# Four graph layers in one kernel: the split of the state moves from GpSimd to ScalarE and VectorE, with other loads and other stage orders

**Profiler page.** How to read it: one execution, slowest core, us unless ns; L and a number is a source line. 1 busy time by engine, 2 the same in 40 slices (tenths; PEclk the granted TensorE clock), 3 DMA queues, 4 the chain that set the end, 5 groups by cost and what they waited for, 6 DMA issues and landing times.

```text
span 161.3 us, 3156 instructions; the slowest of 8 cores (157.9 to 161.3 us)
## 1 busy us (share of the span) xinstructions
PE 142.1 (88%) x1094; PEld 133.2 (83%) x1094; DVE 122.1 (76%) x423; ACT 82.9 (51%) x192; POOL 50.6 (31%) x79
## 2 busy tenths in 40 slices
PE   7557579999999999989998997899999999999830
PEld 7356469989998899888987987599999999989830
DVE  0357598989878986978999999984566229938993
ACT  3250236653555628627377994286722428359710
POOL 0006553485423470525244003300012310160642
PEclk9978999999999999999999999999999999999998
DMA  4989600000000000000000000000000000000003
GB/s 134 178 233 273 248 8 4 2 0 0 6 0 0 0 4 0 2 0 4 2 0 0 0 4 0 0 6 0 0 4 0 0 0 4 0 4 0 4 0 130
DMA packets 2832, 5.06 MB, mean 31 GB/s; under 512 B 256, under 2 KB 1792, under 8 KB 2688
## 3 DMA queue, kind: packets, MB, share of 16 engines
q1 hardware_dynamic: 2816, 4.86, 10.6%
HBM read 4.33 MB, written 0.52 MB: 30 GB/s over the span
## 4 chain that ended last, share of the span: by engine, by line
PE 48%; DVE 29%; DMA 8%; issue 5%; POOL 3%; ACT 2%; SPq 2%; POOLq 1%; DVEq 0%; ACTq 0%
PE bank L431 13%; DMA x_all<-x_nat 8%; PE bank L254 7%; PE bank L420 5%; PE bank L250 4%; PE bank L352 4%; PE bank L251 4%; PE bank L297 3%; PE bank L295 3%; DVE hT L844 3%; DVE stats L871 3%; DVE work L831 2%; PE bank L396 2%; PE bank L358 2%; POOL rstd L1149 2%
## 5 line engine op out<-in xcount | busy, mean ns | idle before, releaser
L1138 POOL TENSOR_TENSOR hT_hi<-hT,unit 128x256 fp32r<-128x256 f32 x20 | 13.3, 669 | 45.5 <-DVE hT L844 31.0
L295 PE MATMUL bank<-adjT_hi,hN_hi 128*128 128x256 f32 x78 | 22.7, 314 | 5.2 <-DVE adjT_lo L720 3.1
L1149 POOL TENSOR_TENSOR rstd<-var_eps,minus_half 128x2 f32<-128x2 f32 x16 | 11.5, 725 | 49.7 <-DVE var_eps L887 37.9
L431 PE MATMUL bank<-lifted,adjT 128*128 128x130 f32 x192 | 23.3, 275 | 0.0
L431 PEld LDWEIGHTS bank<-lifted,adjT 128*128 128x128 f32 x192 | 22.4, 191 | 0.0
L297 PE MATMUL bank<-adjT_lo,hN_hi 128*128 128x256 f32 x78 | 20.9, 291 | 0.0
L295 PEld LDWEIGHTS bank<-adjT_hi,hN_hi 128*128 128x128 f32 x78 | 15.6, 200 | 6.2 <-issue 3.7
L250 PE MATMUL bank<-mT_hi,w_hi 128*128 128x256 f32 x60 | 18.7, 313 | 1.1 <-DVE w_lo L720 1.1
L251 PE MATMUL bank<-mT_hi,w_lo 128*128 128x256 f32 x60 | 16.8, 282 | 0.0
L254 PE MATMUL bank<-mT_lo,w_hi 128*128 128x256 f32 x60 | 16.2, 284 | 0.0
L1142 POOL TENSOR_TENSOR hT_lo<-hT,hT_hi 128x256 fp32r<-128x256 f32 x20 | 15.8, 797 | 0.9
(11 more groups left out here) (143 smaller groups left out, 352.8 us busy)
## 6 DMA issues: line engine op xcount, KB each, us to landing
adjT<-adj_tr SPq DMA_DIRECT2D x4, 256.0 KB, 6.7
mask<-adj_nat SPq DMA_DIRECT2D x1, 1024.0 KB, 12.1
x_all<-x_nat SPq DMA_DIRECT2D x2, 256.0 KB, 7.9
hT<-x_tr SPq DMA_DIRECT2D x2, 256.0 KB, 9.8
temp<-temp_pack SPq DMA_DIRECT2D x1, 512.0 KB, 11.0
out<-x_all SPq DMA_DIRECT2D x4, 128.0 KB, 1.8
temp<-temp_pack SPq DMA_DIRECT2D x1, 384.0 KB, 10.9
keep<-keep_pack SPq DMA_DIRECT2D x1, 260.5 KB, 8.8
```

The lines of the kernel that those rows point to most:

```text
L295: mm(messages_in(g, a), hN_hi[g][:, j, :], adjT_hi[:, j, half(a)], start=(j == 0), stop=False, skip_group_check=True)
L431: last = mm(cheb_rows(g, power, b)[:, t, :], adjT[:, j, tile(b * HT + t)], lifted[g][:, nth, j, :], start=False, stop=(j == NT - 1), skip_ ...
L1138: tt(hT_hi[g][:, half(a)], hT[g][:, half(a)], unit[:, :].to_broadcast([P, H]), ALU.mult).then_inc(h_hi_ready[g], 1)
L1149: tt(rstd[i][g][:, tiles], var_eps[i][g][:, tiles], minus_half[:, tiles], ALU.pow).then_inc(rstd_ready[g], 1)
```

**Timings so far.**

| what | value |
|---|---|
| time, median of 3 (range) | 163.12 us (162.71 to 163.57) |
| profiled execution, span of the slowest core | 161.3 us (cores 157.9 to 161.3) |
| TensorE busy (matmul) | 142.1 us, 88% |
| VectorE busy | 122.1 us, 76% |
| ScalarE busy | 82.9 us, 51% |
| GpSimd busy | 50.6 us, 31% |
| chain that ended last | PE 48%, DVE 29%, DMA 8%, issue 5%, POOL 3%, ACT 2% |
| hT_hi by GpSimd (L1138), mean of 20 | 669 ns |
| hT_lo by GpSimd (L1142), mean of 20 | 797 ns |
| VectorE L837, L844, L831, L825, mean of 20 each | 534, 518, 490, 484 ns |
| VectorE hN_lo from PSUM (L720), mean of 16 | 414 ns |
| bytes read, DMA packets under 2 KB | 4.33 MB, 1792 of 2832 |

**Task.**

```python
# x: (16, 512, 128), adj: (512, 512); layernorm over the last axis
def gated(h):                      # 5 steps
    m = einsum('nm,bmd->bnd', adj, h); av = concat([m, m])
    u3 = h @ u3_w.T + u3_b
    z = sigmoid(av @ w3_w.T + w3_b + u3)
    r = sigmoid(av @ w4_w.T + w4_b + u3)
    hv = tanh(av @ w5_w.T + w5_b + (r * h @ u5_w.T + u5_b))
    return (1 - z) * h + z * hv
x = layernorm(x + gated^5(x))
x = layernorm(x + elu(softmax(mask(leaky(e_src + e_dst))) @ (x @ W)))      # attention
x = layernorm(x + sum_k (adj^k x) @ (weight_k))                            # k = 0..3
x = layernorm(x + sigmoid(softmax(leaky(norm(p_i + q_j) * adj + adj), axis=1) @ x))
```

**Change tried.** The high part of hT moves from GpSimd to ScalarE and the low part to VectorE; so do the sums and the centring of the Chebyshev weights, the diagonal of the mask, and the shares, all to VectorE, while the copies of the folded weights go from VectorE to ScalarE. GpSimd keeps one memset and the powers (root, pair_root). The turned x is no longer loaded: TensorE turns x_all into PSUM, ScalarE copies it. The adjacency is stored by halves of columns, so that each partition's piece of one load is 2 KB instead of two of 1 KB. The identity, u3, u5 and the biases are loaded first, by ScalarE's queue; the weights of the attention come in loads of their own. The written order of stages of every engine is another one.

```diff
-            for q in range(4):
-                tiles, nodes_to = slice(q % 2 * HT, (q % 2 + 1) * HT), half(q // 2)
-                sp.dma_start(adjT[:, tiles, nodes_to], adj_tr[:, tiles, nodes_to]).then_inc(adjT_loaded[q], 16)
-            sp.dma_start(hT[0][:, :], x_tr[:, 0, :]).then_inc(xT_loaded[0], 16)
-            sp.dma_start(keep[:, :], keep_pack).then_inc(keep_loaded, 16)
+            sp.dma_start(adjT[:, 0, 0:HT, :], adj_tr[:, 0, 0:HT, :]).then_inc(adjT_loaded[0], 16)
+            sp.dma_start(adjT[:, 0, HT:NT, :], adj_tr[:, 0, HT:NT, :]).then_inc(adjT_loaded[1], 16)
...
             sp.dma_start(temp[:, 0:gates_end], temp_pack[:, 0:gates_end]).then_inc(gates_loaded, 16)
             sp.dma_start(x_all[:, 1:2], x_nat[:, 1:2]).then_inc(x_loaded[1], 16)
-            sp.dma_start(hT[1][:, :], x_tr[:, 1, :]).then_inc(xT_loaded[1], 16)
+            sp.dma_start(late[:, :], late_pack).then_inc(late_loaded, 16)
+            sp.dma_start(w_ext[:, 0:D], w_gat).then_inc(gat_loaded, 16)
...
+            def start_turn(g, a):            # TensorE
+                pe.wait_ge(x_loaded[g], 16)
+                if not g:
+                    pe.wait_ge(keep_loaded, 16)
+                if g and a:
+                    pe.wait_ge(folded_copied, 1)
+                for t in range(HT):
+                    last = nc.tensor.transpose(turned_in(g, a)[:, tile(t)], x_all[:, g, a * HT + t, :], ident)
+                last.then_inc(x_turned[g], 1)
...
+            def issue_loads():               # ScalarE
+                act.dma_start(keep[:, :], keep_pack).then_inc(keep_loaded, 16)
+            def start_high(g, a):
+                act.wait_ge(x_turned[g], a + 1)
+                copy(hT_hi[g][:, half(a)], turned_in(g, a)).then_inc(h_hi_ready[g], 1)
+            def start_whole(g, a):
+                act.wait_ge(x_turned[g], a + 1)
+                copy(hT[g][:, half(a)], turned_in(g, a)).then_inc(x_copied[g], 1)
+            def state_high(g, step, a):
+                act.wait_ge(h_ready[g], at(step - 1, a))
+                copy(hT_hi[g][:, half(a)], hT[g][:, half(a)]).then_inc(h_hi_ready[g], 1)
...
+            def start_low(g, a):             # VectorE
+                dve.wait_ge(h_hi_ready[g], at(0, a))
+                rest(hT_lo[g][:, half(a)], turned_in(g, a), hT_hi[g][:, half(a)]).then_inc(h_lo_ready[g], 1)
+            def state_low(g, step, a):
+                dve.wait_ge(h_hi_ready[g], at(step, a))
+                rest(hT_lo[g][:, half(a)], hT[g][:, half(a)], hT_hi[g][:, half(a)]).then_inc(h_lo_ready[g], 1)
...
+            def share(g, j):
+                dve.wait_ge(column_inv_ready[g], j + 1)
+                dve.wait_ge(normal_ready[2][g], j // HT + 1)
+                ts(shareN[g][:, j, :], x3N[g][:, j, :], col_inv[g][:, j:j + 1], None, ALU.mult).then_inc(
+                    shares_ready[g], 1)
...
-            def state_high(g, step, a):      # GpSimd
-                tt(hT_hi[g][:, half(a)], hT[g][:, half(a)], unit[:, :].to_broadcast([P, H]), ALU.mult).then_inc(h_hi_ready[g], 1)
-            def state_low(g, step, a):
-                tt(hT_lo[g][:, half(a)], hT[g][:, half(a)], hT_hi[g][:, half(a)].bitcast(F32), ALU.subtract).then_inc(
-                    h_lo_ready[g], 1)
-                    (pair_root, 0), (root, 1, 2, 0), (root, 1, 2, 1), (share, 0, 0), (share, 0, 1), (pair_root, 1),
-                    (share, 0, 2), (share, 0, 3), (share, 1, 0), (share, 1, 1), (share, 1, 2), (share, 1, 3),
+                    (pair_root, 0), (root, 1, 2, 0), (root, 1, 2, 1), (pair_root, 1), (root, 0, 3, 0),
```

More of the change, by code:

```diff
@@ L18, with build @@
 LOWEST = -3.0e38
-KEEP = dict(u3T=(0, 128), ident=(128, 256), a_src=(256, 257), a_dst=(257, 258), a_i=(258, 259), a_j=(259, 260),
-            w3_b=(260, 261), u3_b=(261, 262), w4_b=(262, 263), w5_b=(263, 264), u5_b=(264, 265), w_gatT=(265, 393), u5T=(393, 521))
-TEMP = dict(w4T=(0, 256), w3T=(256, 512), w5T=(512, 768), w_gat=(768, 896), cheb=(896, 1792))
+KEEP = dict(ident=(0, 128), u3T=(128, 256), w3_b=(256, 257), u3_b=(257, 258), w4_b=(258, 259), w5_b=(259, 260),
+            u5_b=(260, 261), u5T=(261, 389))
+LATE = dict(a_src=(0, 1), a_dst=(1, 2), a_i=(2, 3), a_j=(3, 4), w_gatT=(4, 132))
+TEMP = dict(w4T=(0, 256), w5T=(256, 512), w3T=(512, 768), cheb=(768, 1664))
 def at(step, half):
     return 2 * step + half + 1
-def build(nc, x_nat, x_tr, adj_nat, adj_tr, keep_pack, temp_pack, out):
+def build(nc, x_nat, adj_nat, adj_tr, keep_pack, late_pack, temp_pack, w_gat, out):
     _, G, NT, D = x_nat.shape
@@ L60, in build @@
         x_all = wide("x_all", [G, NT, D])
-        adjT = wide("adjT", [NT, N])
-        adjT_hi, adjT_lo = wide("adjT_hi", [NT, N], F32R), wide("adjT_lo", [NT, N], F32R)
+        adjT = wide("adjT", [2, NT, H])
+        adjT_hi, adjT_lo = wide("adjT_hi", [2, NT, H], F32R), wide("adjT_lo", [2, NT, H], F32R)
         mask = wide("mask", [NT, N])
         keep, temp = wide("keep", [KEEP["u5T"][1]]), wide("temp", [TEMP["cheb"][1]])
+        late = wide("late", [LATE["w_gatT"][1]])
         k = {n: keep[:, a:b] for n, (a, b) in KEEP.items()}
+        k.update({n: late[:, a:b] for n, (a, b) in LATE.items()})
         w = {n: temp[:, a:b] for n, (a, b) in TEMP.items()}
@@ L270, in fold @@
                 pe.wait_ge(keep_loaded, 16)
+                pe.wait_ge(late_loaded, 16)
                 psum = gate[1][1]
                 mm(psum[:, 0:P], k["w_gatT"], k["a_dst"].to_broadcast([P, P]), start=True, stop=True)
-                mm(psum[:, P:P + 2], k["w_gatT"], keep[:, KEEP["a_src"][0]:KEEP["a_dst"][1]], start=True, stop=True)
+                mm(psum[:, P:P + 2], k["w_gatT"], late[:, LATE["a_src"][0]:LATE["a_dst"][1]], start=True, stop=True)
                 nc.tensor.transpose(psum[:, 2 * P:3 * P], k["a_i"].to_broadcast([P, P]), ident)
@@ L283, in message_high @@
                     for j in range(HT):
-                        mm(messages_in(g, a), x_all[:, g, j, :], adjT[:, j, half(a)], start=(j == 0), stop=False,
+                        mm(messages_in(g, a), x_all[:, g, j, :], adjT[:, a, j, :], start=(j == 0), stop=False,
                            skip_group_check=True)
@@ L294, in message_high @@
                 for j in range(part * HT, (part + 1) * HT):
-                    mm(messages_in(g, a), hN_hi[g][:, j, :], adjT_hi[:, j, half(a)], start=(j == 0), stop=False,
+                    mm(messages_in(g, a), hN_hi[g][:, j, :], adjT_hi[:, a, j, :], start=(j == 0), stop=False,
                        skip_group_check=True)
-                    mm(messages_in(g, a), hN_hi[g][:, j, :], adjT_lo[:, j, half(a)], start=False, stop=False,
+                    mm(messages_in(g, a), hN_hi[g][:, j, :], adjT_lo[:, a, j, :], start=False, stop=False,
                        skip_group_check=True)
@@ L356, in to_natural @@
                 pe.wait_ge(h_ready[g], at(step, a))
+                if not step:
+                    pe.wait_ge(x_copied[g], a + 1)
                 for t in range(HT):
@@ L376, in project @@
                 pe.wait_ge(folded_copied, 1)
-                pe.wait_ge(x_copied[g], a + 1)
+                if not g:
+                    pe.wait_ge(gat_loaded, 16)
+                pe.wait_ge(x_copied[g], 2 + a + 1)
                 for t in range(a * HT, (a + 1) * HT):
@@ new lines, in _ @@
+                    (message_high, 0, 0, 0, 1), (message_low, 0, 0, 0, 1), (state_part, 0, 0, 0),
+                    (message_high, 0, 0, 1, 0), (message_low, 0, 0, 1, 0), (message_high, 0, 0, 1, 1),
+                    (message_low, 0, 0, 1, 1), (state_part, 0, 0, 1), (r_high, 0, 0, 0), (r_low, 0, 0, 0),
+                    (r_high, 0, 0, 1), (fold,), (r_low, 0, 0, 1), (candidate_part, 0, 0, 1),
+                    (candidate_part, 0, 0, 0), (candidate_state, 0, 0, 0), (z_sum, 0, 0, 0), (z_sum, 0, 0, 1),
@@ new lines, in _ @@
+                    (to_natural, 0, 0, 0), (to_natural, 0, 0, 1), (z_sum, 1, 0, 0), (z_sum, 1, 0, 1),
+                    (candidate_state, 1, 0, 0), (message_high, 0, 1, 0, 0), (candidate_part, 1, 0, 1),
+                    (candidate_state, 1, 0, 1), (message_high, 0, 1, 0, 1), (message_high, 0, 1, 1, 0),
+                    (message_low, 0, 1, 1, 0), (message_high, 0, 1, 1, 1), (message_low, 0, 1, 0, 0),
+                    (message_low, 0, 1, 0, 1), (message_low, 0, 1, 1, 1), (state_part, 0, 1, 0),
@@ new lines, in _ @@
+                    (z_sum, 0, 2, 1), (candidate_part, 0, 2, 1), (candidate_state, 0, 2, 1),
+                    (message_high, 1, 2, 1, 0), (message_low, 1, 2, 1, 0), (message_high, 1, 2, 0, 0),
+                    (message_low, 1, 2, 0, 0), (message_high, 1, 2, 0, 1), (message_low, 1, 2, 0, 1),
+                    (to_natural, 0, 2, 0), (to_natural, 0, 2, 1), (message_high, 1, 2, 1, 1),
+                    (message_low, 1, 2, 1, 1), (message_high, 0, 3, 0, 0), (message_low, 0, 3, 0, 0),
+                    (message_high, 0, 3, 0, 1), (message_low, 0, 3, 0, 1), (message_high, 0, 3, 1, 0),
```

(91 more changed lines are left out.)

448 lines of the change are left out of this document (213 added, 235 removed).

**Forecast.** Loads bound the start, VectorE and TensorE in turns the recurrence, TensorE alone 104 to 140 us, then a tail; 163.1 - 3 - 1.5 - 0.5 = 158 us, range 153.5 to 162.8 us.

**Effect.** Run time went down by 3.2%.

| | before | after |
|---|---|---|
| time, median of 4 (range) | 162.92 us (162.64 to 163.57) | 157.38 us (156.53 to 157.79) |
| ratio, 95% interval | | 0.968 (0.964 to 0.972) |
| spans of the cores, profiled execution | 157.9 to 161.3 us | 152.1 to 155.3 us |
| TensorE, VectorE, ScalarE, GpSimd busy | 142.1, 122.1, 82.9, 50.6 us | 138.4, 117.5, 90.1, 13.1 us |

A forecast was written before the change was run, and what follows sets the result against it.

The forecast's parts named there:

- The loads: At the start: 512 KB less in the queue, gate weights and x first, transposes added back; counted as 3 us gained.
- VectorE: In the recurrence: shorter single steps on the path with GpSimd idle, though VectorE's load hardly falls; counted as 1.5 us gained.
- the four gate lines: VectorE's table lines of 534, 518, 490 and 484 ns in the recurrence, forecast to fall to 410 ns, returning 7.7 us.
- The full stretch of TensorE: From 104 to 140 us TensorE is full and its work stays the same; counted as nothing gained.
- The tail: At the end: GpSimd no longer holds the second graph's root behind shares, but VectorE takes them; counted as 0.5 us gained.
- The way to the other side: VectorE does not speed up with GpSimd idle; its added 9 us land partly where it is full: about 166 us; slower 0.17.

The follow-up runs named there:

- run 32: Not a label ("run" is a verb here): the changed kernel with GpSimd also doing 32 operations that nobody reads; 161.94 us.

**Why the prediction's total held and three of its terms did not.**

The forecast was 158.0 us, the sum of 3 us from the loads at the start, 1.5 us from VectorE running beside an idle GpSimd, and 0.5 us in the tail; 157.38 was measured. The total held by luck: an oversized term and an undersized one made up for each other. In steps from the kernel before, the last state update moved by +0.8 us with the new stage orders alone, by -4.5 when GpSimd's work was taken off it as well, and by -1.0 with the new loads.

**The main cause.** The kernel became 5.5 us faster because GpSimd stopped running beside VectorE in the recurrence. VectorE's operations with both inputs in SBUF took 484 to 534 ns on average before and 420 to 422 ns after, at unchanged size. With the changed kernel as it is, but GpSimd made to run 32 operations that nobody reads, the time rose by 4.6 us to 161.94. That GpSimd's split was itself slow, 0.67 and 0.80 us an operation, is not the cause: on all eight cores of the kernel before, every low half lay finished at least 0.48 us before TensorE took it up. Moving the split of steps 1 to 4 from GpSimd to ScalarE and VectorE in the old kernel, with its old loads and orders, gave a ratio of 0.981, 3.0 us at the last state update; putting GpSimd's early work (first split, Chebyshev weights, diagonal) back into the changed kernel cost 2.5 us there, nearly all of it in the first step, and putting the split of steps 1 to 4 back cost 1.9.

**The loads: 3 us forecast, 1.0 us measured.** The forecast took 512 KB out of the load queue, 2 to 3 us at 178 to 273 GB/s, and counted that as time off the path. This is the step that failed. With the turned x loaded again, 1 KB pieces and the old place of the constants, all state updates came 1.0 us later, and the time could not be told from that of the changed kernel; the pieces alone did nothing. On the profiled cores the weight sums of the gates began at 15.1 us before and at 14.9 after, so hardly any of those bytes had held up the first step. That ScalarE waited 5.55 us for the second graph's x was read as the pace of the loads. The changed kernel copies that x later still, at 18.05 us, and is 2.8 us ahead at that graph's first update.

**VectorE: 1.5 us forecast, about 4.5 us measured.** The mechanism was the right one: VectorE's operations are slow beside GpSimd, 0.42 us against 1.15 in the row that the forecast read. (That row's 0.42 us is not time without GpSimd: it began 0.07 us before a GpSimd operation and ran beside it unharmed. Not every operation is lengthened.) The forecast then gave back 7.7 us for the four gate lines and added the low halves, sums, mask and shares, so that VectorE's load would hardly fall; by its own terms it would rise by 1.5 us. It fell from 122.1 to 117.5, as operations outside the four lines grew shorter too: the mask's of 128x512 went from 755 to 420 ns.

```profile
L817 DVE TENSOR_SCALAR mask<-mask 128x512 f32<-128x512 f32 x4 | 3.0, 755 | 0.0
```

```profile
L884 DVE TENSOR_SCALAR mask<-mask 128x512 f32<-128x512 f32 x4 | 1.7, 420 | 0.0
```

The step that failed is to price the gain by that balance. What counts is how late the operations end that others wait for. VectorE's share of the chain that ended last fell from 29% to 15%. An update of the state that took 0.42 us alone took 0.96 beside GpSimd, and TensorE, ScalarE and the other graph stand behind it; the added low halves were not waited for, as each lay finished 0.47 us or more before TensorE took it up. With the new orders and the old loads, GpSimd's whole old work back cost 4.5 us at the last state update.

**The full stretch of TensorE: nothing forecast, nothing measured.** TensorE was busy for 35.98 of the 36 us from 104 to 140 before. From the first transpose of x2 to the row statistics behind the last lift it was 36.06 us before and 35.99 after.

**The tail: 0.5 us forecast, 0.0 measured.** From there to the end both took 21.3 us. The forecast had the second graph's root held up behind the shares on GpSimd; this step failed, as the root was not held up. Before the change GpSimd sat idle for 1.22 us ahead of it, waiting for VectorE, and it began 3.78 us behind the row statistics, as it does after.

**The way to the other side** (VectorE does not speed up, 166 us) needed the operations to stay slow with GpSimd idle. They did not. Where they were kept slow by a running GpSimd, 161.94 us came out, still under the kernel before.

**The stage orders** had no term, and no reason was given for putting them at nothing. With the new orders, but the old loads and GpSimd's old work, the last state update was 0.8 us later than before: by themselves they gain nothing, and at the end, with the shares on GpSimd, that kernel took 168.44 us, because TensorE then waits for shares ahead of work that others need. Nor do they help behind the first step once the split is off GpSimd: from the first graph's first update to the last update the changed kernel took 65.0 us, the old kernel with only the split of steps 1 to 4 moved 62.7 to 63.0, and neither the old loads nor GpSimd's early work, put back one at a time, changed those 65.0 us by more than 0.1. That leaves the orders, beside three small copies that changed engine, as the likely cost of these 2 us; no run changed the orders alone with the split off GpSimd. Whether the old orders in these steps, with all else as changed, would bring the kernel to about 155 us (an estimate, 157.4 - 2.2) was not run. A rearranged first step in the old kernel gained nothing either: 164.18 us.

**What to carry to other kernels.**

Before balancing work between GpSimd and VectorE, look at the spread of one VectorE operation of one size: where it takes 0.42 us alone and 0.8 to 1.2 beside GpSimd, GpSimd's work is not free even if nobody waits for it. Price a wait by what an experiment or the chain shows behind it, not by its length: a 5.55 us wait for a load was worth at most 1 us, and 0.4 us on many small updates was worth over 4. And an order of stages belongs to the placement that it was made for; taken over without it, it cost 5 us, and behind the first step this new placement ran faster in the old order.

**What the runs showed of the hardware.**

The slowdown of VectorE beside GpSimd depends on where the operands lie. Subtractions of 128x256 with both inputs in SBUF averaged 577 ns with GpSimd running beside them and 418 without; the same subtraction with one input in PSUM stayed at 413 to 420 ns either way. Some operations with one input are hit as well, where both input and output lie in SBUF: a cast of 128x128 took 0.93 against 0.23 us, and the mask's operation of 128x512 took 783 to 979 ns three times beside GpSimd and 418 the fourth time, without it. GpSimd's own operations vary too: its low half of 128x256 took 723 to 1068 ns before the change; what lengthened the long ones was not tested.

TensorE's granted clock fell at the start of several kernels, on some of their cores: from 8 to 20 us it was 0.72 to 0.86 on four of eight cores before the change, and 0.59 on the slowest core with the rearranged first step, where TensorE had waited 2.38 us just before. There matmuls of 256 columns followed each other at 0.21 us instead of 0.12, which is the lower of its two levels, 1.2 and 2.4 GHz. In the changed kernel TensorE was busy for 11.64 of those 12 us on the slowest core, and its clock was 1.00 on all eight.
